# Eight projection loops of a graph transformer written out, with TensorE turning one tile ahead

**Profile.** How to read it: one execution, slowest core, us unless ns; L and a number is a source line. 1 busy time by engine, 2 the same in 40 slices (tenths; PEclk the granted TensorE clock), 3 DMA queues, 4 the chain that set the end, 5 groups by cost and what they waited for, 6 DMA issues and landing times. The chain is left out here.

```text
span 4929.4 us, 69595 instructions
## 1 busy us (share of the span) xinstructions
PE 3459.7 (70%) x16817; PEld 2518.4 (51%) x16817; DVE 2760.6 (56%) x9942; ACT 1241.8 (25%) x4080; POOL 2095.6 (43%) x2171
## 2 busy tenths in 40 slices
PE   0257799977999986339881647777679999953583
PEld 0124333335777773238871525666546666632583
DVE  5645766654566664401114468888758888882002
ACT  0000011101232320001110115555435555530231
POOL 1000677761666661040013027777447666612214
PEclk9979899988999996569995759898889999985796
DMA  2010233331322221033532014444244444400433
GB/s 72 0 59 21 80 103 103 103 95 50 92 85 85 85 87 29 5 116 120 169 129 61 14 41 107 106 106 107 64 125 134 124 127 127 128 25 36 128 119 122
DMA packets 241349, 430.04 MB, mean 87 GB/s; under 512 B 57074, under 2 KB 132004, under 8 KB 241062
## 3 DMA queue, kind: packets, MB, share of 16 engines
q0 software_dynamic: 96256, 252.35, 18.7%
q1 hardware_dynamic: 127528, 158.75, 10.4%
q10 hardware_dynamic: 17280, 15.74, 0.9%
HBM read 373.41 MB, written 53.23 MB: 87 GB/s over the span
## 5 line engine op out<-in xcount | busy, mean ns | idle before, releaser
L730 POOL DMA_INDIRECT sage_rows<-table_y,src_s x896 | 868.0, 969 | 965.6 <-issue 641.0
L789 PE MATMUL sage_ps<-sage_rows,sage_hot 128*128 128x257 f32 (+1 forms) x1792 | 618.5, 441 | 110.5 <-DVE sage_hot L746 52.0
L1755 POOL DMA_INDIRECT g_rows<-table_l,src_g x464 | 460.8, 993 | 417.2 <-POOLq L2064 276.1
L1785 DVE CUSTOM_DVE_ANT_0 g_junk<-g_relu,g_att,g_rows 128x64 f32<-128x64 f32 (+1 forms) x1856 | 510.5, 311 | 223.1 <-ACT g_relu L1964 217.2
L1755 POOL DMA_INDIRECT g_rows<-table,src_g x464 | 485.8, 1047 | 327.7 <-ACT g_weighted L1978 124.4
L769 DVE TENSOR_TENSOR agg<-agg,sage_ps 128x257 f32 (+1 forms) x896 | 378.0, 422 | 414.9 <-PE sage_ps L789 396.8
L1978 ACT ACTIVATE g_weighted<-g_rows,g_weight 128x65 f32<-128x65 f32 (+1 forms) x1856 | 537.6, 365 | 4.6 <-PE g_s L1910 2.6
L1895 PE MATMUL g_z<-g_rows,ident 128*128 128x256 f32 (+1 forms) x928 | 432.5, 549 | 139.3 <-DMA g_rows<-table_l,src_g 110.1
L1322 PE MATMUL e_ps_h<-e_xT,e_wi 128*128 128x128 f32 x2944 | 373.6, 287 | 78.2 <-DMA e_wi<-in_L_ffn_w_dram 39.9
L1910 PE MATMUL g_s<-g_weighted,g_hot 128*128 128x130 f32 (+1 forms) x1856 | 420.7, 353 | 5.5 <-ACT g_weighted L1978 2.6
L789 PEld LDWEIGHTS sage_ps<-sage_rows,sage_hot 128*128 128x128 f32 x1792 | 301.4, 205 | 237.7 <-DMA sage_rows<-table_y,src_s 127.5
(11 more groups left out here) (465 smaller groups left out, 5026.1 us busy)
## 6 DMA issues: line engine op xcount, KB each, us to landing
g_dr_b<-dr_row SPq DMA_DIRECT2D x232, 256.0 KB
e_wi<-in_L_ffn_w_dram SPq DMA_DIRECT2D x54, 512.0 KB, 4.4
e_xin<-sorted_x POOLq DMA_DIRECT2D x120, 128.0 KB, 2.3
sorted_y<-e_out ACTq DMA_DIRECT2D x120, 128.0 KB, 1.7
sage_rows<-table_y,src_s POOLq DMA_INDIRECT x896, 2.8
e_wo<-in_L_ffn_w_dram SPq DMA_DIRECT2D x27, 512.0 KB, 4.1
sorted_x<-clear_zero SPq DMA_DIRECT2D x1, 8192.0 KB
e_wi<-in_L_ffn_W_dram SPq DMA_DIRECT2D x16, 512.0 KB
```

The costliest lines, as they stand in the source:

```text
L730: nc.gpsimd.indirect_dma_start(rows_[:, n % BODY, 0:D], None, table, bass.IndirectOffsetOnAxis(ap=g.src_s[:, n:n + 1], axis=0)).then_inc(g ...
L789: nc.tensor.matmul(ps[n % ring][:, 0:width], hot[:, u, :], rows_[:, u, :], start=True, stop=True).then_inc(summed, 1)
L1755: nc.gpsimd.indirect_dma_start(rows_[:, slot(d) + u, :], None, table, bass.IndirectOffsetOnAxis(ap=g.src_g[:, d * DUO + u:d * DUO + u + 1] ...
L1785: ins = v.tensor_tensor_reduce(junk[:, d % 2, u * GAT_HEADS + h, :], relu[:, d % 3, u * F + h * C:u * F + (h + 1) * C], att[:, h * C:(h + ...
```

**Timings so far.**

| what | value |
|---|---|
| time, median of 3 | 4940.26 us (4936.28 to 4940.49) |
| the profiled execution's own time | 4931.11 us |
| its span, granted clock | 4929.4 us, 0.854 |
| PE, DVE, POOL, ACT busy | 3459.7, 2760.6, 2095.6, 1241.8 us |
| first projection, own<-p_ps L665, first and last start | 334.7 to 488.7 us |
| between the SAGE sums, own<-p_ps L1039 | 1120.2 to 1200.1 us |
| layer 1 projection, xr<-p_ps L1537 | 2691.9 to 2778.6 us |
| attention's output, xr<-p_ps L1644 | 2832.1 to 2887.0 us |
| between the GAT stages, xr<-p_ps L2020 | 3557.5 to 3614.1 us |
| second gate, r1g_ps L571 | 4440.1 to 4494.6 us |
| SAGE gathers L730 | x896, 868.0 us busy, 969 ns each |
| GAT gathers L1755, first and second stage | x464 each, 460.8 and 485.8 us busy |

**Task.**

```python
edge_index = jnp.stack([src, dst])
xn = _layernorm(x, axis=-1)
x = x + _L0_gnn_ref(xn, ...) + _L0_mix_ref(xn[None], ...)[0]
x = x + _L0_ffn_ref(_layernorm(x, axis=-1)[None], ...)[0]
xn = _layernorm(x, axis=-1)
x = x + _L1_gnn_ref(xn, edge_index, ...) + _L1_mix_ref(xn[None], ...)[0]
x = x + _L1_ffn_ref(_layernorm(x, axis=-1)[None], ...)[0]

# _L0_gnn_ref: two SAGE convolutions with a relu between
nbr_mean = segment_sum(x[src], dst) / maximum(deg, 1.0)[:, None]
return nbr_mean @ w_l.T + x @ w_r.T + b
# _L1_gnn_ref: two GATv2 convolutions with a relu between
e = leaky_relu(xl[src] + xr[dst], 0.2)            # xl = x @ Wl, xr = x @ Wr
logit = einsum('ehc,hc->eh', e, att)
a = exp(logit - segment_max(logit, dst)[dst])
out = segment_sum((a / segment_sum(a, dst)[dst])[:, :, None] * xl[src], dst)
```

**Change tried.**

`project` has no hardware loop any more: the 25 tiles are written out, row and turned-row buffers are three deep, the product banks 6 // parts deep. TensorE turns tile t + 1 before it multiplies tile t, ScalarE copies one tile ahead, VectorE fills two tiles ahead. Five callers that only copied a row now hand in the row itself (`source`), and two relus move from VectorE into ScalarE's copy (`bend`). In `gat` the spread stands behind the step's z on TensorE, and VectorE reads it behind the first of the step's two logit groups. The SAGE stages run 440 slots.

```diff
-SLOTS_S = BODIES_S * BODY
+SLOTS_S = PAIRS_S
...
+    R = 3
+    deep = 6 // len(parts)
...
+            def prepare(t):
+                if fill and t < T:
+                    if t >= R:
+                        ve.wait_ge(turned_s, t - R + 1)
+                    fill(row[:, t % R, :], t, lk).then_inc(rows_ready, 1)
+
+            prepare(0)
+            prepare(1)
+            for t in range(T):
+                prepare(t + 2)
+                ve.wait_ge(product, t + 1)
+                take_dve(t, bank(t), lk).then_inc(dve_done, 1)
...
+            def turn(t):
+                if fill:
+                    pe.wait_ge(rows_ready, t + 1)
+                if t >= 2:
+                    pe.wait_ge(copied, t - 1)
+                of = row[:, t % R, :] if fill else source(t)
+                for b in range(kin):
+                    last = nc.tensor.transpose(ps_t[:, t % 2, b * P:(b + 1) * P], of[:, b * P:(b + 1) * P], c.ident[:])
+                last.then_inc(turned_s, 1)
+
+            turn(0)
+            for t in range(T):
+                if t + 1 < T:
+                    turn(t + 1)
+                pe.wait_ge(copied, t + 1)
+                if t >= deep:
+                    if take_act:
+                        pe.wait_ge(act_done, t - deep + 1)
+                    pe.wait_ge(dve_done, t - deep + 1)
+                for m, (col, w) in enumerate(parts):
                     for b in range(kin):
...
+            copy(0)
+            for t in range(T):
+                if t + 1 < T:
+                    copy(t + 1)
                 if take_act:
-                    take(UN - 1)
+                    ac.wait_ge(product, t + 1)
+                    if store and t >= 2:
+                        ac.wait_ge(stored[t % 2], t // 2 * 16)
+                    take_act(t, bank(t), t % 2).then_inc(act_done, 1)
...
-            for n in range(BODIES_S * BODY):
+            for n in range(SLOTS_S):
...
-        project(nc, s, c, "j0", 2, wt, [(0, D)], fill, take_dve, None, 2)
+        project(nc, s, c, "j0", 2, wt, [(0, D)], take_dve, source=lambda k: g.qk[:, k, 0:D])
...
-                if stage == 7 and chain:
-                    vector(k)
...
                     if d < ND:
                         logits(d, u)
+                    if u == 0 and stage == 7 and chain:
+                        vector(k)
...
-                    elif stage == 7:
-                        spread(k)
                 if d < ND:
...
                     mix(d, tiles[d % 2 * DUO:(d % 2 + 1) * DUO])
+                if stage == 7 and 0 <= k < BLOCKS_G:
+                    spread(k)
                 if d >= SUM:
                     sums(d - SUM)
```

More of the change, by code:

```diff
@@ L54, in link @@
     return step
[L57 to L62, removed]
 def tile(buf, k):
@@ L503, in _, with project @@
             nc.scalar.activation(sd[:], sd[:], ACT.Sqrt).then_inc(act, 1)
[L506 to L512, removed]
+def project(nc, s, c, name, kin, weight, parts, take_dve, take_act=None, source=None, fill=None, bend=None, store=None):
     rows_ready, turned_s, copied, product, act_done, dve_done, chain = (
@@ L523, in project @@
     stored = [s(f"{name}_stored{n}") for n in range(2)]
-    steps = [(u, u % 2) for u in range(UN)]
-    made = lambda i, u: i * UN + u + 1 + UN
-    free = lambda i, u: i * UN + u + 1 + UN - back(u, 2, UN)
+    R = 3
+    deep = 6 // len(parts)
     with ExitStack() as x:
-        row = x.enter_context(nc.sbuf_tensor(name + "_row", [P, 2, kin * P], F32))
-        rowT = x.enter_context(nc.sbuf_tensor(name + "_rowT", [P, 2, kin * P], F32))
+        row = x.enter_context(nc.sbuf_tensor(name + "_row", [P, R, kin * P], F32)) if fill else None
+        rowT = x.enter_context(nc.sbuf_tensor(name + "_rowT", [P, R, kin * P], F32))
@@ L530, in project @@
         ps_t = x.enter_context(nc.psum_tensor(name + "_ps_t", [P, 2, 512], F32))
-        ps = [x.enter_context(nc.psum_tensor(f"{name}_ps{n}", [P, 512], F32)) for n in range(2 * len(parts))]
+        ps = [x.enter_context(nc.psum_tensor(f"{name}_ps{n}", [P, 512], F32)) for n in range(deep * len(parts))]
         block = x.enter_context(nc.Block())
-        bank = lambda slot: (lambda n: ps[slot * len(parts) + n])
+        bank = lambda t: (lambda n: ps[t % deep * len(parts) + n])
         @block.vector
@@ L536, in _ @@
         def _(ve):
[L537 to L550, removed]
-                take(UN - 1)
-                assert lk.count[0] == links * UN, lk.count
+            lk = link(ve, chain)
@@ L554, in _ @@
+            def prepare(t):
[9 more added lines that the diff above has]
+                take_dve(t, bank(t), lk).then_inc(dve_done, 1)
         @block.tensor
         def _(pe):
-            pe.sem_inc(turned_s, UN)
@@ L557, in _ @@
[L557 to L561, removed]
-                    for b in range(kin):
[L563 to L573, removed]
+            def turn(t):
[7 more added lines that the diff above has]
+                last.then_inc(turned_s, 1)
@@ new lines, in _ @@
+            turn(0)
[8 more added lines that the diff above has]
+                for m, (col, w) in enumerate(parts):
+                    for b in range(kin):
+                        last = nc.tensor.matmul(bank(t)(m)[:, 0:w], rowT[:, t % R, b * P:(b + 1) * P],
+                                                weight[:, b, col:col + w], start=(b == 0), stop=(b == kin - 1))
+                last.then_inc(product, 1)
@@ L575, in _, with copy @@
         @block.scalar
         def _(ac):
[L577 to L592, removed]
+            def copy(t):
+                ac.wait_ge(turned_s, t + 1)
+                if t >= R:
+                    ac.wait_ge(product, t - R + 1)
+                if bend:
+                    nc.scalar.activation(rowT[:, t % R, :], ps_t[:, t % 2, 0:kin * P], bend).then_inc(copied, 1)
+                else:
+                    nc.scalar.copy(rowT[:, t % R, :], ps_t[:, t % 2, 0:kin * P]).then_inc(copied, 1)
@@ L599, in _ @@
                 dram, out = store
[L600 to L608, removed]
+                for t in range(T):
+                    sp.wait_ge(act_done, t + 1)
+                    sp.dma_start(dram[t * P:(t + 1) * P, :], out[:, t % 2, :]).then_inc(stored[t % 2], 16)
+                for n in range(2):
+                    sp.wait_ge(stored[n], 16 * ((T + 1 - n) // 2))
 H0, HD = 8, 32
@@ L674, in take_act @@
                 return nc.scalar.copy(yout[:, slot, :], bank(0)[:, 0:D])
-            project(nc, s, c, "p0", 2, wt, [(0, D), (D, 2 * D), (3 * D, 2 * D)], fill, take_dve, take_act, 3,
+            project(nc, s, c, "p0", 2, wt, [(0, D), (D, 2 * D), (3 * D, 2 * D)], take_dve, take_act, fill=fill,
                     store=(g.table_y, yout))
@@ L752, in _ @@
                 one_hot(i, 1)
-                for u in range(BODY):
+                for u in range(min(BODY, SLOTS_S - i * BODY)):
                     q = u // GROUP
-                    if u % GROUP == 1 and 1 <= q and q + 1 < quarter:
+                    if u % GROUP == 1 and 1 <= q and q + 1 < quarter and i * BODY + u + GROUP < SLOTS_S:
                         one_hot(i, q + 1)
@@ L1034, in fill @@
             v = nc.vector
-            lk(v.scalar_tensor_tensor(row, tile(g.agg, k)[:, 0:D], tile_col(g.inv_deg, k), tile(g.own, k), ALU.mult, ALU.add))
-            return v.tensor_scalar(row, row, 0.0, None, ALU.max)
+            return v.scalar_tensor_tensor(row, tile(g.agg, k)[:, 0:D], tile_col(g.inv_deg, k), tile(g.own, k), ALU.mult, ALU.add)
         def take_dve(k, bank, lk):
@@ L1042, in take_act @@
             return nc.scalar.copy(yout[:, slot, :], bank(0)[:, 0:D])
-        project(nc, s, c, "p1", 2, wt, [(0, D), (D, D)], fill, take_dve, take_act, 1, store=(g.table_y, yout))
+        project(nc, s, c, "p1", 2, wt, [(0, D), (D, D)], take_dve, take_act, fill=fill, bend=ACT.Relu, store=(g.table_y, yout))
 def tile_col(buf, k):
@@ L1073, in _ @@
                 sp.wait_ge(loaded, 16)
-        def fill(row, k, lk):
-            return nc.vector.tensor_copy(row, tile(g.qk, k)[:, 0:D])
         def take_dve(k, bank, lk):
@@ L1103, in _ @@
                 sp.wait_ge(loaded, 32)
-        def fill(row, k, lk):
-            return nc.vector.tensor_copy(row, tile(g.xn, k))
         def take_dve(k, bank, lk):
             return nc.vector.tensor_tensor(tile(prob, k), bank(0)[:, 0:ne], bg[:], ALU.add)
-        project(nc, s, c, name + "g", 2, wg, [(0, ne)], fill, take_dve, None, 0)
+        project(nc, s, c, name + "g", 2, wg, [(0, ne)], take_dve, source=lambda k: g.xn[:, k, :])
         one, two, both = sb("one", [P, T, ne]), sb("two", [P, T, ne]), sb("both", [P, T, ne])
@@ L1544, in take_act @@
             return nc.scalar.copy(yout[:, slot, 1:C1 + 1], bank(0)[:, 0:C1])
-        project(nc, s, c, "p2", 2, wt, [(0, L), (L, 2 * C1), (L + 2 * C1, 2 * C1)], fill, take_dve, take_act, 0, store=(g.table_l, yout))
```

(12 more changed lines are left out.)

**Forecast.** Dense stages were to be bound by TensorE's own work, or VectorE's 1.8 us a tile in the join. Savings of 175 us (projections), 20 (slots), 55 and 5 (attention stages) sum to 255 us: 4,685 us, range 4,610 to 4,770.

**After the run.** Run time went down by 7.4%.

The changed kernel takes 4570.66 us (median of 4, 4565.51 to 4573.46) against 4938.27 us for the kernel before in the same comparison: a ratio of 0.9258, 95% interval 0.9242 to 0.9274.

The account below looks back on a forecast made before the run.

Parts of the forecast that it names:

- the eight dense loops: Eight projections, about 640 us of the span: hiding the copy and writing out the loop save 175 us together.
- ScalarE's copy of the turned tile: Eight projections: TensorE idles for this copy; turning one tile ahead hides it, 200 tiles x 0.45 us, about 90 us.
- the turns of the loop: Eight projections: every fifth tile waits 2.60 us for VectorE; written out, some 32 such waits disappear, about 80 us.
- the gate stages at 37 us: Gate stages: with copy and loop turns gone, TensorE's own work remains; 54 us should end near 37 us.
- the join at 50 us: Join: VectorE's 1.8 us a tile remains; 81 us should end near 50 us.
- the rival that would end slower: Wide projections: denser work lowers TensorE's clock, 4.9 us a tile becomes some 9; about 4,975 us; chance of slower 0.02.
- The spread behind z: Attention stages: most of TensorE's wait for the drop factor is covered; about 55 us in the second, 5 us in the first.
- The 16 padded slots: Two-row gather sums: 16 padded slots go, at 0.95 + 0.30 us each, saving 20 us.

**Why the prediction was too cautious.**

The forecast was 255 us less, 4,685 us; the kernel took 368 us less, 4570.66 us. The direction and the places were right. The main cause of the result is the rewriting of the eight dense loops: from 619.7 us (the forecast had about 640) to 369.2 us together, 250.5 us of the 359 us by which the profiled span shrank.

For these loops the forecast was 175 us, from two prices: 90 us for ScalarE's copy of the turned tile, hidden by turning the next tile before the product, and 80 us for the turns of the loop, where every fifth tile waits until VectorE has taken the product before it. With both taken back in written-out code the eight loops took 176.8 us more (546.0 us, the kernel 4744.18 us), so the two together were sized about right. That is luck, because each was wrong (points 1 and 2). The step that failed is that the rest of the rewriting was put at nothing: 73.7 us were still missing to the 619.7 us of the kernel before, of which 48.9 us went with the hardware loop itself (point 2; some 17 us of them stand in the waits that the 80 us were read from) and 24.8 us with the new buffers and fills (point 3). Most of what is left of the miss is in the padded slots and the spread (points 5 and 6).

1. *The copy hidden by turning one tile ahead was put at 0.45 us a tile, 90 us.* It is the largest single part, and it was put too low: with only the turning ahead taken back, the eight loops took 125.0 us more (494.2 us) and the kernel 4691.7 us instead of 4570.66 us; taken back with every fifth tile waiting for VectorE as well, it made 112.5 us (546.0 against 433.5 us). What was wrong is the row that the price was read from. TensorE's products show 0.45 to 0.49 us of idle time a tile. But the operand that waits for the copy is the one that the weight loader (PEld) loads, and its waits in the kernel before are longer (us in total, times, longest):

```profile
PEld p_ps L571 <- ACT p_rowT L590: 95.0, 125, 1.0
...
PEld r1g_ps L571 <- ACT r1g_rowT L590: 22.3, 25, 0.9
...
PEld r0g_ps L571 <- ACT r0g_rowT L590: 22.3, 25, 0.9
...
PEld j_ps L571 <- ACT j_rowT L590: 21.6, 25, 0.9
```

   The loader's rows sum to 161 us, 0.8 us a tile. That a stopped loader also loses the load which would have run under the last product is a reading of these rows; no run tests it by itself. In the five stages where TensorE or its loader is the limit, the turning ahead was worth 17.6 to 20.4 us, 0.73 to 0.85 us for each of 24 tiles; in gate 1, where the clock was 0.50 throughout, 20.2 us. Where VectorE sets the pace (the join), it was worth 6.9 us. The Trainium skill says in "Perfetto Trace Analysis", section "Identifying the Most-Contended Engine", that the busy share of the matmul row is a poor measure of headroom, since its instructions are pipelined, and that the loader's share is one of the better ones. This case agrees: gate 1 before showed the products busy for 37.95 of 54 us and the loader for 27.92 us, and the stage then ended in 27.9 us. The forecast had left the gate stages at 37 us, TensorE's work by the products' row.

2. *The loop's turns were put at 80 us, 32 times the 2.60 us that one turn in the join waited for VectorE's row.* That turn was a long one: in gate 1 a turn waited 1.10 us, and over the eight stages, each from its first tile on, these waits sum to 64.3 us. The wait alone, put back at every fifth tile in written-out code, was worth 64.3 us where tiles are turned ahead (4638.31 us) and 51.8 us where they are not. But the hardware loop had a price of its own: with the old order, the old buffers and the wait at every fifth tile, only written out, the stages took 570.8 us instead of 619.7 us, 48.9 us less. Some 17 us of it stand in the same waits, 46.9 us in that run instead of 64.3 us (0.47 instead of 1.10 us for a turn of gate 1). The join alone gave 18.7 us, and its granted clock stood at 0.87 instead of 0.59. No run tells the rest apart.

3. *Nothing was put down for the rows read in place, the fills two tiles ahead, the moved relus and the deeper rings.* Together they were worth 24.8 us (570.8 to 546.0 us). Without the copy of its row VectorE was busy for 38.32 us in the join instead of 45.06 us; the forecast had left it at VectorE's 1.8 us a tile and the join at 50 us, and it ended in 39.5 us.

4. *The clock was the rival that would end slower:* TensorE drawn down to the lower level in the wide stages by denser work. It did the contrary: from 0.92 to 1.00 in the first projection, 0.89 to 0.98 between the SAGE sums, 0.96 to 1.00 in layer 1's projection, 0.75 to 0.96 between the GAT stages, 0.59 to 0.93 in the join, 0.50 to 0.90 in the attention's output. With the turning ahead taken back but the gap filled by idle turns, the attention's output ran at 0.96 and took 30.4 us instead of 43.0 us at 0.50; all stages gained 18.5 us in this way. That is the clock's part of the turning ahead only. For the whole rewriting it can be bounded: each stage's busy time of the products before, times the share that the risen clock takes off it, sums to some 65 us, an estimate. So the clock is a part of the 250.5 us and not the main one.

5. *The spread behind z was put at 55 us in the second GAT stage and 5 us in the first.* With the spread ahead of z again the gathers of the second stage lasted 716.6 us instead of 648.2 us, 68 us or 2.4 us for each of 29 blocks; those of the first stayed at 601 to 604 us in all three. The mechanism was right: the loader's wait for the factor fell in both stages, from 61.2 to 6.3 us in the first and from 65.4 to 16.3 us in the second, but only the stage that holds its gathers back gains.

6. *The 16 padded slots were put at 1.25 us each, the pace of the gathers.* With 448 slots again the two stretches took 30 us more, 1.9 us a slot. Another 7 us beside the gathers' 20 lie at the ends of the two sums: from the start of the last gather to that of the last add VectorE took 8.0 and 7.7 us with 448 slots (8.4 and 8.5 us in the kernel before), and 4.4 us at both ends in the changed kernel. In the kernel before TensorE stood at 0.51 of its clock from 1083 to 1100 us, a sum's product took 1.22 us there instead of 0.70 us, and one started every 1.7 us, where a gather came every 1.25 us. Why the lower clock comes with the padded slots no run tells. Some 10 us of what these stretches lost did not come back with the slots, and its cause stays open.

**What to carry to other kernels.**

When a product's stationary operand waits for an engine that TensorE itself feeds, price the wait by the weight loader's row, not by the products' row, and then ask which engine is next: the gain ends there (here VectorE at 38.3 of 40 us in the join). Price also what a rewriting moves beside the waits that you can see: here a short hardware loop around double buffers cost twice, 52 to 64 us by the wait at its turns and 49 us more by the loop itself, over 40 turns of eight loops. Take away a wait in a stage only if that stage is what holds its supply back: the same move gave 68 us in one GAT stage and nothing in the other.

**What the hardware showed.**

The gates kept the half clock although TensorE's records fill 28.96 of 29 us after the change, and 47.18 of 48 us in the run that fills the gap with idle turns. The attention's output stayed at 0.50 with 34.49 of 43 us filled (turned right before its product), ran at 0.96 with the gap filled, 26.34 of 31 us, and at 0.90 in the changed kernel with only 18.14 of 30 us. There the clock was 0.69 from 2619 to 2623 us with the records filling 4.00 of 4 us, then 1.00, and it stayed there to 2643 us with 2.25 to 2.60 of every 4 us filled from 2627 us on.

The Trainium skill's "TensorE: Matmul & The Clock Gate", section "Part 1: The HAM clock gate (the "warmup" mystery)", ties the higher level to how busy TensorE has been. The attention's output, whose clock rose when the gap was filled, agrees; the gates do not, if busy is read from the records. No run tells why.
